# A gated cross-attention and ternary feed-forward layer on one core: operand splitting moved into PSUM, a new hand order, and batches written out

## The chip, the cores and the metric

The kernel runs on one core of one Trainium2 chip. The core has five engines, each with its own instruction queue executed in order: TensorE (PE, matmul), VectorE (DVE), ScalarE (ACT), GpSimd (POOL) and SyncE (SP, which here issues every DMA). They meet only through semaphores. The metric is device time in microseconds, the median over the runs; lower is better.

## The reference, cut to what matters

Eight batches of 512 tokens with 256 channels, 16 heads of 16, and a context of 512 tokens with 128 channels.

```python
q, k, v    = heads(xn @ Wq + bq), heads(xn @ Wk + bk), heads(xn @ Wv + bv)   # xn = layernorm(x)
y          = softmax(causal(q @ k.T / 4)) @ v
qc, kc, vc = heads(xn @ Wcq + bcq), heads(ctx @ Wck + bck), heads(ctx @ Wcv + bcv)
y          = y + softmax(qc @ kc.T / 4) @ vc
x          = x + tanh(g_xattn) * (y @ Wp + bp)
h = bit_linear(layernorm(x), w1)          # activations rounded to 8 bits per token, ternary weights
h = silu(depthwise_conv1d(h, 3 taps) + conv_b)
x = x + tanh(g_ffn) * bit_linear(h, w2)   # the round of h needs each token's largest |h| first
```

## The kernel before

**Units.** One batch is written as 128 units (`ALL`). Each unit holds one `attend`: PE multiplies a 128-column block of keys with up to 512 queries of one head into one of two PSUM slots (`ps_st`), and ACT takes the exponential of the slot into `probs`. A group `g` of 4 heads takes 32 units: 8 steps (4 causal blocks of widths 512, 384, 256 and 128, then 4 context blocks of 512) of 4 heads. After each step PE multiplies the four heads' `probs` with the values (`weigh`, into `ps_y`). `attend` u on PE waits for the exponential of u-2.

**Maxima.** The softmax shift is a true row maximum. For each group, PE computes all scores once more, the other way round, in 27 PSUM banks (`MAX_BANKS`, two slots `ps_max`), DVE reduces each bank to negated maxima, PE turns these (`shift`), ACT and POOL split them into a bf16 part and its remainder, and SP copies the rows into two extra rows of the query stack (`shift_low` on SP), on which the attends of that group wait (`shifts_in`). The 27 banks of a group are laid into a window of units: `w0` to `w3` open the windows of groups 2, 3, 0 of the next batch and 1 of the next batch. `spread_maxima` deals banks to the units of a window by static weights (`WORK`).

**Splitting.** For precision with bf16 matmuls q, k, qc and kc are each split into three bf16 parts, whose products are stacked along the contraction (96 rows). Per batch there are 8 such tiles of 128x512 (4 kinds, 2 halves of the heads). For each, ACT writes the high part (`high`) and the full value (`full`, called `free_projection` in the order), and POOL makes rest, middle and low part with three TENSOR_TENSOR instructions (`rest_of`, lines 586, 588, 590). SP then writes the parts to DRAM (`parts_out`), reads them back as blocks (`blocks`) and copies rows within the stack (`repeats`); each step waits for the one before.

**The order.** Everything else (projections, transposes, layernorm pieces, feed-forward) is placed at a unit by the table `AT` in `plan()`; `put(unit, name, ahead, ...)` places a step, with `ahead` -1 for the previous batch's feed-forward and +1 for the next batch's projections. Every engine walks the same list and emits its own share, so the list fixes the order on each engine, not the time. These steps share three PSUM banks (`misc`), taken in turn.

**Feed-forward.** Eight tiles i of 128x512: PE `hidden`, DVE `unscale`, ACT `mid_tap` and `right_tap`, POOL `add_right`, DVE `left_tap`, ACT `tanh`, DVE `silu`. Two buffers `hid`, so `unscale` i waits for `left_tap` i-2. Then DVE `act_max` (8), PE `peak`, DVE `peak_take`, POOL `rediagonal` (a diagonal of the factors), PE `respread` (ones times that diagonal, which lays the factors along all partitions), POOL `scale` and DVE `round` (8 each), PE `ffn_out`. `diagonal` and `spread` do the same for the first rounding.

**The batch loop.** `run` writes out iterations -1, 0 and 1, puts iterations 2 to 6 in a hardware loop over a register, and writes out 7 and 8. Iteration -1 holds only the first batch's preparation, iteration 8 only the last batch's feed-forward.

```python
    take(iteration(1), 1)
    with eng.Fori(2, B - 1) as b:
        take(plan(), b)
    take(iteration(B - 1), B - 1)
```

Of the kernel before, what the change touches and what calls it, by code (L numbers as in the profile page):

```python
# [54 lines left out]
def width(step):  # L55
# [8 lines left out]

    "w0": 22, "w1": 56, "w2": 86, "w3": 117,

    "weigh": 1,
# [25 lines left out]
FREES = ("norm_copy", "free_projection", "shift_high", "divide", "y_copy", "add_residual", "z_copy", "spread_copy", "unscale", "peak_take",  # L93
# [3 lines left out]
def plan(first=False):  # L97
# [11 lines left out]
    def projection(unit, ahead, half):  # L109
        for n in range(len(KINDS) + 2):  # L110
            at = unit + AT["projection_gap"] * n
            put(at, "project", ahead, half, n)
            put(at + 1, "project_end", ahead, half, n)
            high = at + AT["high_lag"]
            put(high, "high", ahead, half, n)

            put(high + AT["full_lag"] if n < len(KINDS) else at + AT["values_lag"], "free_projection", ahead, half, n)
            put(at + AT["values_lag"], "rest", ahead, half, n)
            if n < len(KINDS):
                put(at + 5, "parts_out", ahead, half, n)  # L120
                put(at + 8, "blocks", ahead, half, n)
                put(at + 11, "repeats", ahead, half, n)

    projection(AT["projection_1"], 1, 1)
    projection(AT["projection_0"], 1, 0)
# [19 lines left out]
    put(AT["quantise"] + 3, "diagonal", -1)  # L145
# [4 lines left out]
    for i in range(NF):  # L150
        at = AT["hidden"] + AT["hidden_gap"] * i
# [64 lines left out]
def spread_maxima(more):  # L216

    load = []
    for unit in range(ALL):
# [5 lines left out]
        for name, _, args in more[unit]:  # L225
            for n in range(2):
                both[n] += WORK.get(name, (0, 0))[n]
            if name == "rest" and args[1] >= len(KINDS):
                both[1] += 3
# [1016 lines left out]
```

## Time and profile before

| | us |
|---|---|
| median of 3 runs | 1415.4 |
| lowest, highest run | 1415.04, 1424.17 |
| span of the profiled execution | 1416.4 |
| busy in it: PE, DVE, ACT, POOL | 1135.9, 1016.2, 782.7, 508.1 |

The profile is of one execution. Busy time counts instructions of an engine that do work; waits, register and branch instructions do not count. A matmul's recorded duration contains the time to drain the array, in which the next one may already run, so a busy PE is not a PE at its peak. The granted clock (PEclk) is the share of the 2.4 GHz that TensorE was given; it has two levels, 1.2 and 2.4 GHz, so 0.5 to 1.0.

### The profile page before, as it was taken

The numbers are of one execution on the slowest core, as the hardware profiler recorded it, in microseconds if no ns is written. First come the engines' busy times: TensorE is split into PE (matmuls) and PEld (weight loads), VectorE is DVE, ScalarE is ACT, GpSimd is POOL, SyncE is SP. The second block draws the span as 40 slices with busy tenths as digits, with TensorE's granted clock in tenths as the row PEclk, the third lists the DMA queues.
The fourth block names the chain that finished last, engine by engine and source line by source line (L and its number), as shares of the span: only waits on it lengthen the run. The fifth ranks groups of instructions, "written<-read, shape, count | busy, mean of one in ns | idle before, by whom it ended". The sixth has DMA issues, their size and how long they took to land.

```text
span 1416.4 us, 22696 instructions
## 1 busy us (share of the span) xinstructions
PE 1135.9 (80%) x6950; PEld 515.3 (36%) x6950; DVE 1016.2 (72%) x2012; ACT 782.7 (55%) x1538; POOL 508.1 (36%) x451
## 2 busy tenths in 40 slices
PE   4388899788988889787897889887897889897622
PEld 2143435333343334343343334433353334432301
DVE  4378575978677884878668884879759785886374
ACT  1034666585556745585456754476555855586240
POOL 6241404261423533162432634144332624232133
PEclk9589999998999999999999989999998998999755
DMA  4543324232160505223060503305051412500000
GB/s 138 123 99 74 79 57 112 61 85 51 37 152 2 135 2 129 61 68 68 30 161 1 133 3 98 93 23 113 17 136 38 102 35 56 110 2 1 16 0 15
DMA packets 82692, 96.12 MB, mean 68 GB/s; under 512 B 10615, under 2 KB 79226, under 8 KB 79482
## 3 DMA queue, kind: packets, MB, share of 16 engines
q1 hardware_dynamic: 82554, 94.43, 27.8%
q8 instruction: 69, 1.13, 0.3%
q14 instruction: 69, 0.57, 0.1%
HBM read 39.35 MB, written 29.36 MB: 49 GB/s over the span
## 4 chain that ended last, share of the span: by engine, by line
PE 43%; DVE 26%; issue 14%; ACT 8%; POOL 4%; DMA 2%; SPq 1%; DVEq 1%; ACTq 0%; POOLq 0%
DVE maxima L869 9%; PE ps_max L1066 9%; PE ps_y L1090 8%; PE ps_st L1108 7%; PE misc L1041 5%; ACT probs L694 3%; DVE act_max L949 3%; PE misc L1210 2%; PE misc L1151 2%; PE misc L1048 2%; DVE act L969 1%; DVE stats L809 1%; DVE taps L938 1%; PE misc L1125 1%; ACT taps L718 1%
## 5 line engine op out<-in xcount | busy, mean ns | idle before, releaser
L694 ACT ACTIVATE probs<-ps_st 128x512 f32<-128x512 f32 (+3 forms) x1024 | 517.3, 518 | 447.0 <-PE ps_st L1108 224.4
L869 DVE TENSOR_REDUCE maxima<-ps_max 128x1 f32<-128x512 f32 (+3 forms) x864 | 555.6, 665 | 279.3 <-PE ps_max L1068 168.5
L1066 PE MATMUL ps_max<-stack_kc,stack_qc 96*128 96x512 bf16 x512 | 216.5, 425 | 71.9 <-DVE maxima L869 64.8
L1090 PE MATMUL ps_y<-probs,val 128*17 128x512 f32 (+3 forms) x2048 | 243.5, 549 | 6.3 <-ACT y_raw L684 4.5
L1108 PE MATMUL ps_st<-stack_qc,stack_kc 98*128 98x512 bf16 x512 | 206.6, 410 | 18.0 <-ACT probs L694 15.6
L1066 PE MATMUL ps_max<-stack_k,stack_q 96*128 96x384 bf16 (+3 forms) x512 | 146.9, 320 | 35.0 <-DVE maxima L869 20.2
L1108 PE MATMUL ps_st<-stack_q,stack_k 98*128 98x256 bf16 (+3 forms) x512 | 160.4, 318 | 17.9 <-ACT probs L694 12.1
L596 POOL TENSOR_TENSOR shifts<-shifts_full,shifts 8x512 bf16<-8x512 f32 x32 | 38.6, 1206 | 323.2 <-ACT shifts_full L675 323.2
L1066 PEld LDWEIGHTS ps_max<-stack_kc,stack_qc 96*128 96x128 bf16 x512 | 51.1, 100 | 218.5 <-DVE maxima L869 169.2
L607 POOL TENSOR_TENSOR taps<-taps,scaled 128x512 f32<-128x512 f32 x64 | 82.2, 1284 | 134.5 <-ACT scaled L723 134.4
L586 POOL TENSOR_TENSOR rest<-rest,parts 128x512 f32<-128x512 f32 x64 | 75.0, 1172 | 124.7 <-ACT rest L667 124.7
L1111 PE MATMUL ps_st<-mask_k,ident_bf 128*128 128x128 bf16 x512 | 116.1, 228 | 0.0
L1068 PE MATMUL ps_max<-mask_q,ident_bf 128*128 128x128 bf16 x512 | 105.0, 230 | 0.0
L1066 PEld LDWEIGHTS ps_max<-stack_k,stack_q 96*128 96x128 bf16 x512 | 52.0, 102 | 135.7 <-DVE maxima L869 71.5
L637 POOL TENSOR_TENSOR scaled<-act,unscale 128x512 f32<-128x512 f32 x64 | 81.7, 1289 | 42.9 <-ACT unscale L733 29.4
L1108 PEld LDWEIGHTS ps_st<-stack_q,stack_k 98*128 98x128 bf16 x512 | 51.7, 101 | 100.0 <-ACT probs L694 65.9
L1108 PEld LDWEIGHTS ps_st<-stack_qc,stack_kc 98*128 98x128 bf16 x512 | 51.7, 101 | 78.8 <-ACT probs L694 52.4
L590 POOL TENSOR_TENSOR parts<-rest,parts 128x512 bf16<-128x512 f32 x64 | 78.1, 1220 | 5.0
L588 POOL TENSOR_TENSOR parts<-rest,zero 128x512 bf16<-128x512 f32 x64 | 72.4, 1131 | 5.0
L938 DVE SCALAR_TENSOR_TENSOR taps<-hid,conv_taps,taps 128x512 f32<-128x512 f32 x64 | 58.5, 914 | 15.4 <-POOL taps L607 15.4
L611 POOL TENSOR_TENSOR diag<-ident,tok 128x512 f32<-128x512 f32 x16 | 20.7, 1291 | 130.5 <-DVE tok L963 78.6
L1111 PEld LDWEIGHTS ps_st<-mask_k,ident_bf 128*128 128x128 bf16 x512 | 52.7, 103 | 38.5 <-issue 18.9
(144 smaller groups left out, 1639.4 us busy)
## 6 DMA issues: line engine op xcount, KB each, us to landing
split_parts<-parts SPq DMA_DIRECT2D x64, 384.0 KB, 3.5
stack_q<-split_parts SPq DMA_DIRECT2D x48, 128.0 KB, 3.5
stack_k<-split_parts SPq DMA_DIRECT2D x48, 128.0 KB, 3.8
stack_qc<-split_parts SPq DMA_DIRECT2D x48, 128.0 KB, 3.9
stack_kc<-split_parts SPq DMA_DIRECT2D x48, 128.0 KB, 3.8
x_in<-in_x_dram SPq DMA_DIRECT2D x8, 512.0 KB, 5.0
stack_q<-stack_q SPq DMA_DIRECT2D x16, 256.0 KB, 3.2
stack_k<-stack_k SPq DMA_DIRECT2D x16, 256.0 KB, 3.3
```

Source lines behind the costliest of these rows:

```text
L586: pool.tensor_tensor(slot, slot, parts[:, n % 2, 0, :], ALU.subtract).then_inc(rest_ready, 1)
L590: pool.tensor_tensor(parts[:, n % 2, 2, :], slot, parts[:, n % 2, 1, :], ALU.subtract).then_inc(low_ready, 1)
L607: pool.tensor_tensor(tap, tap, right[:, i % 2, :], ALU.add).then_inc(two_taps, 1)
L637: pool.tensor_tensor(scaled[:, i % 2, :], act2[:, i, :], rescale[:, :], ALU.mult).then_inc(scaled_ready, 1)
L694: act.activation(probs[:, s % 2, hh, 0:w], ps_st[:, hh % 2, 0:w], ACT.Exp, scale=SCALE).then_inc(probs_ready, 1)
L869: dve.tensor_reduce(maxima[:, g % 2, t, typ * GH + h0:typ * GH + h0 + n], src, AX.X, ALU.max, negate=True).then_inc(max_done, 1)
L938: dve.scalar_tensor_tensor(tap, hid[:, i % 2, 0:T], conv_taps[:, i, 0:1], tap, ALU.mult, ALU.add).then_inc(all_taps, 1)
L1066: mm = pe.matmul(o, q[0:KR, head, t * P:(t + 1) * P], key[0:KR, head, 0:w], start=True, stop=(typ == 1))
L1068: mm = pe.matmul(o[:, w - P:w], ident_bf[:, :], mask_q[:, :], start=False, stop=True)
L1090: mm = pe.matmul(ps_y[32 * hh:32 * hh + D + 1, T - w:T], val[:, typ, j, g * GH + hh, :], probs[:, s % 2, hh, 0:w], start=(j == 0), stop=(j ...
L1108: mm = pe.matmul(o, key[0:KS_ROWS, head, j * P:(j + 1) * P], q[0:KS_ROWS, head, T - w:T], start=True, stop=(typ == 1))
L1111: mm = pe.matmul(o[:, 0:P], ident_bf[:, :], mask_k[:, :], start=False, stop=True)
```

## The change

- The three parts of q/k tiles are all written by ACT from PSUM. Between them PE subtracts the part just written from the PSUM bank, by a matmul of a minus-identity (`minus_bf`) with the part (`less`), accumulating. POOL's three instructions and the tile `rest` are gone.
- The maxima are split before the transpose: POOL makes the bf16 part and remainder on 128x32 elements (`shift_split`), PE transposes both as bf16, ACT copies once (`shift_copy`), SP sends the rows as before.
- `right_tap` is done by POOL (tensor_scalar), not ACT.
- `spread` and `respread` are four transposes of a broadcast column; the two diagonals on POOL are gone.
- The three `misc` banks are given out in the order in which they come free, not in turn.
- The two layernorms have scratch of their own.
- Every number of the order is new, with a list of units for each projection and each hidden tile.
- All batches are written out; no loop is left.

```diff
 AT = {
-    "w0": 22, "w1": 56, "w2": 86, "w3": 117,
...
-    "projection_gap": 3, "high_lag": 2, "full_lag": 1, "values_lag": 3, "projection_1": 122, "projection_0": 57,
-
-    "load": 15, "add_bias": 31, "norm": 35, "norm_turn": 47, "norm_copy_lag": 2,
-
-    "copy_self": 19, "copy_context": 4, "turn_lag": 3, "divide_lag": 2, "shift_lag": 1, "shift_high_lag": 1,
-
-    "y_turn": 13, "y_copy_lag": 2, "combine": 17, "add_lag": 2,
-
-    "ffn_norm": 22, "quantise": 32, "z_turn": 41, "hidden": 44, "hidden_gap": 4, "unscale_lag": 1, "mid_lag": 2,
-    "left_lag": 6, "tanh_lag": 8, "silu_lag": 11, "act_max": 86, "peak_lag": 1, "respread_lag": 2,
-    "round_gap": 2, "round_lag": 1, "ffn_out": 119,
+    'w0': 9,
+    'w1': 55,
+    'w2': 82,
+    'w3': 118,
...
+    'projection_0': [63, 68, 74, 76, 77, 82],
+    'projection_1': [122, 125, 128, 132, 136, 138],
+    'load': 24,
+    'add_bias': 42,
+    'norm': 26,
+    'norm_turn': 48,
...
+    'shift_lag': 3,
+    'shift_copy_lag': 1,
+    'y_turn': 12,
...
+    'ffn_norm': 21,
+    'quantise': 33,
+    'z_turn': 40,
+    'hidden': [45, 49, 53, 57, 61, 65, 69, 73],
+    'unscale_lag': 1,
+    'mid_lag': 4,
+    'left_lag': 6,
+    'tanh_lag': 10,
+    'silu_lag': 12,
+    'act_max': 85,
...
+    'ffn_out': 122,
 }
...
+    def projection(ahead, half):
+        for n, at in enumerate(AT[f"projection_{half}"]):
             put(at, "project", ahead, half, n)
             put(at + 1, "project_end", ahead, half, n)
...
+                for part in range(3):
+                    put(at + AT["high_lag"] + AT["part_gap"] * part, "part", ahead, half, n, part)
+                for part in range(2):
+                    put(at + AT["high_lag"] + AT["part_gap"] * part + AT["less_lag"], "less", ahead, half, n, part)
+                low = at + AT["high_lag"] + 2 * AT["part_gap"]
+                put(low, "free_projection", ahead, half, n)
+                put(low + 1, "parts_out", ahead, half, n)
+                put(low + 4, "blocks", ahead, half, n)
+                put(low + 7, "repeats", ahead, half, n)
+            else:
+                put(at + AT["values_lag"], "values", ahead, half, n)
...
+    for b in range(-1, B + 1):
+        for name, ahead, args in iteration(b):
             if name in todo:
                 todo[name](b + ahead, *args)
-
-    take(iteration(-1), -1)
-    take(iteration(0), 0)
-    take(iteration(1), 1)
-    with eng.Fori(2, B - 1) as b:
-        take(plan(), b)
-    take(iteration(B - 1), B - 1)
-    take(iteration(B), B)
...
+            def shift_split(b, g):
+
+                pool.wait_ge(max_done, b * G * NMAX + (g + 1) * NMAX)
...
+                high, low = (max_parts[:, g % 2, :, part, :] for part in range(2))
+                pool.tensor_copy(high, maxima[:, g % 2, :, :]).then_inc(max_high, 1)
+                pool.wait_ge(max_high, b * G + g + 1)
+                pool.tensor_tensor(low, maxima[:, g % 2, :, :], high, ALU.subtract).then_inc(max_split, 1)
...
+            def right_tap_of(b, i):
+
+                wait_freed(pool, b, "hidden", i)
+                pool.tensor_scalar(right[:, i % 2, :], hid[:, i % 2, 2:T + 2], conv_taps[:, i, 2:3], None, ALU.mult).then_inc(right_tap, 1)
...
+            def part_of(b, half, n, part):
+                nth = b * 2 * len(KINDS) + half * len(KINDS) + n
+                if part == 0:
                     wait_filled(act, b, "project", half, n)
                     wait(act, parts_out[n % 2], (b * len(KINDS) + (half * len(KINDS) + n) // 2) * 16)
...
+                else:
+                    act.wait_ge(part_taken[part - 1], nth + 1)
+                bank, biases = bank_of(b, "project", half, n), bias[KINDS[n]][:, half:half + 1]
+                ins = act.activation(parts[:, n % 2, part, :], bank, ACT.Identity, bias=biases)
...
+            def less(b, half, n, part):
+
+                nth = b * 2 * len(KINDS) + half * len(KINDS) + n
+                pe.wait_ge(part_ready[part], nth + 1)
+                pe.matmul(bank_of(b, "project", half, n), minus_bf[:, :], parts[:, n % 2, part, :], start=False, stop=True,
+                          skip_group_check=True).then_inc(part_taken[part], 1)
...
+            def turn_wide(bank, factors):
+
+                for t in range(NT):
+                    mm = pe.transpose(bank[:, t * P:(t + 1) * P], factors[:, t:t + 1].to_broadcast([P, P]), ident[:, :])
+                return mm
```

## Rows read from the trace of the kernel before

**Rows 1.** The page: shares of the span in the chain that ended last
```profile
PE 43%; DVE 26%; issue 14%; ACT 8%; POOL 4%; DMA 2%; SPq 1%; DVEq 1%; ACTq 0%; POOLq 0%
```
**Rows 2.** Busy time by window (from:to, length; per engine busy us, instructions; clock; DMA; GB/s)
```profile
0.00:85.60 85.60, 44.31 (x145) 19.93 (x146) 37.45 (x71) 11.93 (x19) 33.19 (x35) 0.76 0.43 108
...
225.10:384.70 159.60, 138.90 (x866) 62.79 (x866) 122.76 (x249) 97.73 (x194) 61.84 (x54) 0.93 0.30 72
...
544.90:708.50 163.60, 139.05 (x865) 63.71 (x864) 123.55 (x249) 97.37 (x193) 61.99 (x55) 0.93 0.29 71
...
1329.00:1416.40 87.40, 26.84 (x100) 14.14 (x100) 49.53 (x93) 20.35 (x32) 23.85 (x19) 0.60 0.02 6
```
**Rows 3.** Waits of the whole span: us in total, times, longest us
```profile
PE misc L1041 <- issue: 11.8, 5, 3.0
```
**Rows 4.** Busy time by window again, for seven stretches of batch 1
```profile
225.10:252.60 27.50, 27.27 (x197) 15.56 (x196) 19.01 (x40) 17.07 (x37) 11.02 (x11) 1.00 0.71 161
252.60:281.00 28.40, 21.19 (x133) 8.42 (x130) 26.08 (x83) 13.85 (x30) 7.26 (x8) 0.90 0.23 59
281.00:318.40 37.40, 31.91 (x192) 15.05 (x191) 28.59 (x45) 31.31 (x57) 23.83 (x19) 0.99 0.33 78
318.40:325.00 6.60, 5.14 (x42) 1.98 (x41) 6.16 (x10) 5.06 (x13) 2.15 (x3) 1.00 0.63 148
325.00:360.00 35.00, 29.13 (x174) 11.19 (x172) 29.02 (x49) 17.52 (x36) 8.57 (x8) 0.85 0.13 26
360.00:371.50 11.50, 11.36 (x67) 4.65 (x68) 8.20 (x15) 5.99 (x12) 4.58 (x5) 0.70 0.01 1
371.50:384.70 13.20, 12.88 (x73) 5.94 (x72) 5.70 (x12) 6.94 (x14) 4.43 (x4) 1.00 0.12 41
```
**Rows 5.** Groups by line and shape: count, busy us, mean ns, idle before
```profile
L869 DVE TENSOR_REDUCE maxima<-ps_max 128x1 f32<-128x512 f32 x640 | 422.2, 684 | 163.4 <-PE ps_max L1066 106.2 <-PE ps_max L1068 54.0
...
L607 POOL TENSOR_TENSOR taps<-taps,scaled 128x512 f32<-128x512 f32 x64 | 82.2, 1284 | 134.5 <-ACT scaled L723 134.4
...
L590 POOL TENSOR_TENSOR parts<-rest,parts 128x512 bf16<-128x512 f32 x64 | 78.1, 1220 | 5.0
...
L723 ACT ACTIVATE scaled<-hid,conv_taps 128x512 f32<-128x512 f32 x64 | 46.4, 724 | 0.0
...
L596 POOL TENSOR_TENSOR shifts<-shifts_full,shifts 8x512 bf16<-8x512 f32 x32 | 38.6, 1206 | 323.2 <-ACT shifts_full L675 323.2
...
L661 ACT ACTIVATE parts<-misc,b_k 128x512 bf16<-128x512 f32 x16 | 10.9, 682 | 2.3 <-PE misc L1041 2.3
...
L565 POOL TENSOR_SCALAR_AFFINE_SELECT ident<-ident 128x128 f32<-128x128 f32 x1 | 0.3, 292 | 0.0
```
**Rows 6.** Timeline (start, length, what): bf16 matmuls of 512 columns, two and one
```profile
303.42 0.59 PE L1177 MATMUL misc<-zqT,w1T 128*128 128x512 bf16 x2
...
540.27 0.38 PE L1108 MATMUL ps_st<-stack_qc,stack_kc 98*128 98x512 bf16 x1
```
**Rows 7.** Waits in batch 1 (225.1 to 384.7 us)
```profile
PE ps_st L1108 <- DMA stack_qc<-shifts: 2.4, 1, 2.4
```
**Rows 8.** Timeline of the last feed-forward, after the last attend
```profile
1360.75 0.69 DVE L932 TENSOR_TENSOR hid<-misc,unscale 128x512 f32<-128x512 f32 x1
...
1366.64 0.68 DVE L932 TENSOR_TENSOR hid<-misc,unscale 128x512 f32<-128x512 f32 x1
...
1388.03 1.12 PE L1186 MATMUL misc<-ident,act_max 128*128 128x128 f32 x4 [19.62 <-DVE act_max L949]
...
1390.84 1.04 POOL L611 TENSOR_TENSOR diag<-ident,tok 128x512 f32<-128x512 f32 x1 [12.94 <-DVE tok L963]
1391.93 2.08 PE L1193 MATMUL misc<-diag,ones 128*128 128x512 f32 x2 [2.79 <-POOL diag L611]
```
**Rows 9.** Timeline of the start: the first q tile on its way
```profile
28.35 0.69 ACT L661 ACTIVATE parts<-misc,b_q 128x512 bf16<-128x512 f32 x1 [3.89 <-PE misc L1041]
...
33.33 0.37 SPq L505 DMA_DIRECT2D split_parts<-parts  x1
```

More of the change, by code:

```diff
@@ L91 @@
          "peak", "respread", "ffn_out", "abs_total", "weights_turn")
-FREES = ("norm_copy", "free_projection", "shift_high", "divide", "y_copy", "add_residual", "z_copy", "spread_copy", "unscale", "peak_take",
+FREES = ("norm_copy", "free_projection", "shift_copy", "divide", "y_copy", "add_residual", "z_copy", "spread_copy", "unscale", "peak_take",
          "respread_copy", "result", "abs_mean", "weights_copy")
@@ L150, in plan @@
     for i in range(NF):
-        at = AT["hidden"] + AT["hidden_gap"] * i
+        at = AT["hidden"][i]
         put(at, "hidden", -1, i)
@@ L207 @@
         "y_turn": (2, 0), "norm_turn": (2, 0), "z_turn": (2, 0), "spread": (4, 0), "hidden": (2, 0), "peak": (2, 0),
-        "respread": (4, 0), "ffn_out": (4, 0), "ffn_out_end": (4, 0), "free_projection": (0, 0), "divide": (0, 2),
+        "respread": (4, 0), "ffn_out": (4, 0), "ffn_out_end": (4, 0), "less": (2, 0), "values": (0, 3), "divide": (0, 2),
         "add_residual": (0, 3), "ffn_norm": (0, 1), "norm": (0, 1), "quantise": (0, 3), "unscale": (0, 3),
@@ L243, in spread_maxima, with place_uses @@
     return behind
+PLANS = {first: plan(first) for first in (True, False)}
 def iteration(b):
-    return [step for step in plan(b == 0) if 0 <= b + step[1] < B]
-def number_uses():
-    numbers, freed = {}, set()
+    return [step for step in PLANS[b == 0] if 0 <= b + step[1] < B]
+def place_uses():
+    places, open_banks, turns = {}, list(range(MISC)), [0] * MISC
     for b in range(-1, B + 1):
@@ L857, in maxima_of @@
                 if lo == 0:
-                    if g >= 2:
-                        wait_filled(dve, b, "shift", g - 2)
-                    elif not isinstance(b, int) or b > 0:
-                        wait_filled(dve, b - 1, "shift", g + 2)
+                    wait(dve, max_split, b * G + g - 1)
                 for k in range(lo, hi):
@@ L979, in result @@
                 free(ins, b, "ffn_out", n)
-            run(dve, {"weights": weights, "abs_mean": abs_mean, "weights_copy": weights_copy, "norm": norm, "rest": values, "maxima": maxima_of, "divide": divide,
+            run(dve, {"weights": weights, "abs_mean": abs_mean, "weights_copy": weights_copy, "norm": norm, "values": values, "maxima": maxima_of, "divide": divide,
                       "add_residual": add_residual, "ffn_norm": ffn_norm, "quantise": quantise, "unscale": unscale_of,
@@ L1212, in ffn_out_part @@
                 return mm
-            run(pe, dict(abs_total=abs_total, weights_turn=weights_turn, norm_turn=norm_turn, project=project, project_end=project_end, combine_end=combine_end, maxima=maxima_of, shift=shift, attend=attend,
+            run(pe, dict(abs_total=abs_total, weights_turn=weights_turn, norm_turn=norm_turn, project=project, project_end=project_end, less=less, combine_end=combine_end, maxima=maxima_of, shift=shift, attend=attend,
                          finish=finish, turn=turn, y_turn=y_turn, combine=combine, z_turn=z_turn, spread=spread,
```

184 lines of the change are left out of this document (76 added, 108 removed).

## Prediction

> **What bounds the kernel now.** I read the chain that ended last first. It is led by no single engine: PE 43%, DVE 26%, and 14% is "issue", time in which an engine waited for nothing that the profile shows [rows 1]. So I cut the span into windows at the first exponential of each batch. Four things stand there [rows 2]: 85.6 us before the first attend, 159.6 us for a batch that is written out, 163.6 us for one in the loop, and 87.4 us after the last attend. The busy times of the two kinds of batch are alike (PE 138.9 and 139.1, DVE 122.8 and 123.6), so the loop costs time and no work.
>
> The list of waits says where: the projection matmul of line 1041 waited 11.8 us on "issue" [rows 3]. The waits are five, the longest 3.0. Four of them fall where the loop jumps back, at the end of iterations 2 to 5, and hold nearly all of it; line 1041 is merely the first matmul behind the jump.
>
> Inside batch 1 no engine is full on average, but nearly every stretch has one that is [rows 4]. In units 0 to 24 (27.5 us) PE is busy 27.3. In units 24 to 48 (28.4) it is DVE, 26.1. Units 48 to 72 are the longest, 37.4 us: ACT 31.3, DVE 28.6, PE 31.9, POOL 23.8, chained through taps, parts and banks, so nobody is full and all wait. Units 72 to 80 take 6.6, 80 to 112 35.0 (DVE 29.0), 112 to 120 11.5 (PE 11.4, at a mean clock of 0.70) and 120 to 128 13.2 (PE 12.9). Gain is in moving work out of a full engine's stretch into one where that engine has room.
>
> **The loop.** Written out, the jumps are gone: -12 us. The bounds: 8 us if a third of the wait is made up later by engines that run on, and 16, four times the 4.0 us between 163.6 and 159.6 [rows 2]. I take the waits as they stand. Code that runs straight through is no new thing here: batch 1 is such code and is the faster kind.
>
> **The batch, by stretches.** I count from both orders what moves, and price it by rows.
>
> A bank of maxima costs DVE 0.684 us [rows 5] and PE one 512-column matmul. Two of these take 0.59 us and one 0.38 [rows 6], so one more costs 0.21 to 0.22 in a busy stream. `less` is such a matmul: 16 a batch, 3.5 us of PE in all. Its bounds are 0.21 and, if nothing overlaps it, 0.38.
>
> - *Units 120 to 8.* Banks rise from 12 to 24: DVE gets 8.2 us more, but had 23.5 - 13 = 10 us free. PE gets 12 x 0.22 = 2.6, seven `less` 1.5, the first half of ffn_out about 1, and loses the v projection, about 1.8. PE sets this stretch: +3.5.
> - *Units 8 to 24.* PE receives that v projection and loses three banks and some small steps: +1.5.
> - *Units 24 to 48.* 19 banks become 11, -8 x 0.684 = -5.5 on DVE, which sets it. The two layernorms stay: -5.5.
> - *Units 48 to 72.* Projections start at 63, not 57. POOL loses 3 x about 1.2 us a tile [rows 5] for four tiles here and gains six right taps. ACT loses six right taps (6 x 0.724 = 4.3), two `full` and one shift copy, in sum 7 us: 31.3 becomes 24. What remains is DVE, 28.6 plus one bank. With the idle share that DVE has where it leads (26.1 of 28.4) this gives 31.5: -6.
> - *Units 72 to 80.* Here the moved projections arrive: PE 5 us more than 5.1, so 10.1: +3.5.
> - *Units 80 to 112.* 28 banks become 23, -3.4 on DVE, plus a late silu 0.8: -2.6.
> - *Units 112 to 120.* PE loses the shift and two small steps: -1.
>
> Sum: +3.5 +1.5 -5.5 -6 +3.5 -2.6 -1 = -6.6 us a batch.
>
> **Waits that the change adds.** `less` makes PE wait in order for ACT's part of 0.682 us [rows 5]; behind it stand the attend and its exponential. Where PE is the late one (units 120 to 8) the part is long written. Where it is not, PE had idle time anyway. The bounds are nothing and 0.7 for each of eight in the slack stretches, 5.6; I take 1. Shift rows of group 2 already come late: the attend waited 2.4 us for them [rows 7]. Now shift stands a unit later and the units before are shorter, while POOL's 1.206 [rows 5] and an ACT copy leave the path: from -1 to +3, I take +0.5. The k stack of half 1 must land before group 2's first bank, now at unit 11, not 22; from SP's order I find it just in time, 0 to 3, I take 0.8. In sum +2.3, so a batch gains 4.3. Over eight batches, of which the first has no feed-forward and the last no projections, I count seven: -30 us. With neither wait it would be -46, with all of them at their upper bound +35.
>
> **POOL's new work.** The right tap has one tensor input. Bounds: 0.29 us, the one-input instruction on a quarter of the elements, and 1.28, the two-input add [rows 5]. I take 0.8, between four times 0.29 and the fixed part in it. Eight of these and eight adds are 17 us in 28 units of over 1.2 us, so POOL is not late even at 1.28. The split of the maxima is two instructions on 32 elements, 0.1 to 1.2 [rows 5], hidden under three units of shift lag except at the start.
>
> The GPSIMD Engine Reference of the Trainium skill (section Engine selection) speaks against this edit: elementwise work belongs on VectorE, and a one-input operation on GpSimd runs roughly at line rate, a two-input one about twice as slow. By its one-input measurement, 0.77 us for 512 elements, the sum would not change, and no row here shows a one-input operation of that size.
>
> **The ends.** In the last feed-forward two tiles take 5.9 us, from 1360.75 to 1366.64 [rows 8], by unscale 0.69, mid tap 0.81, right tap 0.71, add 1.28, left tap 0.75, silu. With the right tap beside the mid tap the round is 4.4 to 5.1; four such rounds: -4. The diagonal 1.04 and matmuls 2.08 become one set of transposes like the 1.12 one [rows 8]: -2, and -0.8 for the first spread. At the start the q parts take 28.35 to 33.33 [rows 9]; three parts of 0.69 and two cold `less` need 3.5: -1.5. The shift chain loses a POOL and an ACT instruction, less the split: -1.5. Sum -10, bounds -4 and -14.
>
> **The sum** against the profiled execution: 1416.4 - 12 - 30 - 10 = 1364. Its span is 1.0 over the median, so I forecast **1363**.
>
> **Rivals.** (a) The waits stay small and the balance comes in full: -46 and the other terms at their best, 1416 - 46 - 16 - 14 = 1340. For it: DVE and PE loads are evener in every stretch. Against: two slots in every ring leave little room.
> (b) The new order gains nothing, since the lags of one unit (`values`, `divide`, `add_residual` stand in or right behind the unit of their matmul) let DVE wait in order; only loop and ends pay: 1416 - 12 - 10 = 1394.
> (c) The clock. It fell to a mean of 0.90 in units 24 to 48 and 0.85 in 80 to 112, the stretches in which DVE leads and PE has least to do, and was 0.70 in units 112 to 120, where PE then was full [rows 4]. The new order takes more banks out of just these: units 21 to 36 hold none. If each of two episodes a batch costs 1 us more on coming out of it, 1363 + 15 = 1378.
> TensorE: Matmul & The Clock Gate, of the Trainium skill (section HAM oscillation), describes the same: gaps between matmuls bring the half clock back, and the work after the gap pays. The trace agrees with 0.70 and 11.36 of 11.5 us busy.
> (d) Slower. Every `less` stands between ACT and PE in order, and two of a tile come a unit apart, so exponentials, parts and attends run in single file. 128 of them at 0.75 us (the part, and a handover) are 96 us. It decides from 0.41 us each, the 52 us of gain over 128. For it: ACT was nearly full in units 48 to 72. Against: ACT has lost more than it gets there, and half of the tiles lie where PE is late. Time: 1363 + 96 - 12 already counted = 1447.
>
> **Chances.** My forecast 0.5, with a range of its own of 1348 to 1382; (a) 0.15; (c) 0.13; (b) 0.13; (d) 0.09. Leaving out (d) and the outer edge of (a), the range is 1332 to 1402. A measurement of this kernel can tell about 1% from no change, 14 us: faster than 1401 takes forecast, (a), (c) and most of (b), 0.84; within 1% 0.08; slower 0.08.
>
> **What the profile after would show.** No wait on issue over 2 us at a batch border; written-out batches of about 155 us, all alike; 24 to 48 at about 23 us, 48 to 72 at about 31.5, 120 to 8 at 27; POOL's busy time near 290 us, ACT's near 760; waits of `less` on ACT under 30 us in all; group 2's attend waiting for shift rows under 3 us a batch; a tail of 80 us and a start of 82. I am wrong if 120 to 8 grows by over 6 us, if DVE's waits for PE banks grow in units 48 to 72, or if PE's clock stays at half through units 80 to 120.

## The result and the profile after

The changed kernel takes **1322.4 us** (median; 1320.9 to 1324.7) against 1415.2 (1410.9 to 1424.2) for the kernel before on the same chip, a ratio of 0.9331 with an interval of [0.9300, 0.9362]. The forecast was 1363 with a range of 1332 to 1402: the direction was right, the gain was 93 us and not 52, and the time lies 10 us under the range.

The page's busy times, its row of TensorE's clock (40 slices, tenths of full speed) and the shares of the chain that ended last, beside [rows 1]:

```profile
PE 1098.3 (83%) x7056; PEld 502.7 (38%) x7110; DVE 999.2 (76%) x2012; ACT 774.9 (59%) x1506; POOL 343.7 (26%) x341
...
PEclk9779999999999999999999999999999999997965
...
PE 46%; DVE 34%; DMA 7%; issue 4%; POOL 4%; ACT 3%; SPq 2%; DVEq 0%; POOLq 0%; ACTq 0%
```

"issue" fell from 14% to 4% and ACT from 8% to 3% of the chain; PE and DVE now hold 80% of it. The clock is near full from the fourth slice to the 36th.

The same windows as in [rows 2] and [rows 4], columns as there: the start, batch 1, what follows the last attend, then batch 2 cut at units 0, 8, 24, 48, 72, 80, 112, 120 and 128.

```profile
0.00:88.90 88.90, 48.57 (x158) 21.20 (x161) 38.84 (x73) 15.43 (x23) 16.94 (x23) 0.83 0.47 108
227.00:374.00 147.00, 133.01 (x879) 61.62 (x885) 120.18 (x249) 96.15 (x189) 40.93 (x40) 0.99 0.36 78
1234.90:1319.10 84.20, 21.43 (x103) 12.47 (x104) 48.48 (x93) 15.78 (x24) 33.46 (x25) 0.66 0.03 9
374.00:387.60 13.60, 12.56 (x71) 5.72 (x71) 10.33 (x18) 9.11 (x17) 0.00 (x0) 1.00 0.85 174
387.60:404.40 16.80, 16.67 (x134) 10.50 (x132) 11.22 (x23) 8.85 (x20) 1.12 (x3) 1.00 0.74 161
404.40:428.20 23.80, 18.64 (x121) 7.21 (x122) 20.28 (x79) 12.74 (x28) 3.95 (x6) 0.93 0.09 27
428.20:457.90 29.70, 27.83 (x171) 11.97 (x174) 26.51 (x42) 25.54 (x48) 17.37 (x14) 1.00 0.12 28
457.90:469.50 11.60, 10.46 (x70) 5.42 (x72) 10.48 (x17) 8.30 (x20) 6.78 (x5) 1.00 0.69 137
469.50:498.50 29.00, 25.14 (x183) 10.61 (x183) 26.68 (x46) 18.31 (x39) 6.20 (x7) 1.00 0.46 83
498.50:505.50 7.00, 6.50 (x49) 2.57 (x48) 6.94 (x14) 5.04 (x9) 5.53 (x6) 1.00 0.00 0
505.50:521.10 15.60, 15.13 (x93) 7.53 (x92) 7.73 (x16) 8.24 (x14) 0.00 (x0) 1.00 0.18 61
```

What to see: all steady batches take 146.3 to 147.1 us. In units 48 to 72 PE, DVE and ACT are evenly loaded and PE, at 27.8 of 29.7 us, leads. The half clock is left in one short episode a batch (0.93 in units 24 to 48, 1.00 elsewhere). Set beside [rows 2] the start has grown by 3.3 us, the tail has shrunk by 3.2.

The groups of the operations that the change adds and of the left tap (mean ns of one behind the busy time), then the waits (total, times, longest):

```profile
L611 POOL TENSOR_SCALAR scaled<-hid,conv_taps 128x512 f32<-128x512 f32 x64 | 106.1, 1657 | 75.1 <-DVE hid L918 74.5
L618 POOL TENSOR_TENSOR taps<-taps,scaled 128x512 f32<-128x512 f32 x64 | 81.3, 1270 | 34.3 <-ACT taps L711 28.5
L924 DVE SCALAR_TENSOR_TENSOR taps<-hid,conv_taps,taps 128x512 f32<-128x512 f32 x64 | 55.9, 873 | 15.2 <-POOL taps L618 15.2
L1023 PE MATMUL misc<-parts,minus_bf 128*128 128x512 bf16 x103 | 40.2, 391 | 10.1 <-ACT parts L658 8.7
```

```profile
PEld misc L1023 <- ACT parts L658: 28.9, 50, 2.4
...
PEld ps_st L1102 <- DMA stack_qc<-shifts: 1.8, 3, 1.4
PE ps_st L1102 <- DMA stack_qc<-shifts: 1.1, 1, 1.1
```

### The profile page after: what moved, and what is told of

Read it like the earlier page. It is cut to its first block, busy times and chain, and to the rows that moved or that the text cites. A ratio compares the mean times of both kernels' runs of the same rounds, so it can differ in the third digit from the quotient of the medians.

```text
span 1319.1 us, 19753 instructions
## 1 busy us (share of the span) xinstructions
PE 1098.3 (83%) x7056; PEld 502.7 (38%) x7110; DVE 999.2 (76%) x2012; ACT 774.9 (59%) x1506; POOL 343.7 (26%) x341
## 4 chain that ended last, share of the span: by engine, by line
PE 46%; DVE 34%; DMA 7%; issue 4%; POOL 4%; ACT 3%; SPq 2%; DVEq 0%; POOLq 0%; ACTq 0%
DVE maxima L855 13%; PE ps_max L1059 10%; PE ps_y L1084 9%; PE ps_st L1102 7%; PE misc L1034 5%; DVE act_max L935 4%; PE misc L1208 2%; PE misc L1145 2%; PE misc L1041 2%; DMA split_parts<-parts 2%; DVE act L955 2%; POOL scaled L611 2%; PE ps_max L1061 2%; DMA stack_k<-split_parts 1%; DVE hid L918 1%
## 5 line engine op out<-in xcount | busy, mean ns | idle before, releaser
L855 DVE TENSOR_REDUCE maxima<-ps_max 128x1 f32<-128x512 f32 (+3 forms) x864 | 547.7, 663 | 194.7 <-PE ps_max L1061 112.1
L1059 PE MATMUL ps_max<-stack_kc,stack_qc 96*128 96x512 bf16 x512 | 199.6, 401 | 57.3 <-DVE maxima L855 46.8
L1084 PE MATMUL ps_y<-probs,val 128*17 128x512 f32 (+3 forms) x2048 | 233.4, 528 | 1.8 <-ACT probs L687 1.0
L1102 PE MATMUL ps_st<-stack_qc,stack_kc 98*128 98x512 bf16 x512 | 193.8, 388 | 16.3 <-ACT probs L687 14.0
L625 POOL TENSOR_TENSOR y_self<-y_self,y_ctx 128x256 f32<-128x256 f32 x32 | 23.3, 727 | 541.1 <-DVE y_ctx L869 541.1
L1059 PE MATMUL ps_max<-stack_k,stack_q 96*128 96x384 bf16 (+3 forms) x512 | 139.8, 307 | 26.1 <-DVE maxima L855 17.4
L611 POOL TENSOR_SCALAR scaled<-hid,conv_taps 128x512 f32<-128x512 f32 x64 | 106.1, 1657 | 75.1 <-DVE hid L918 74.5
L618 POOL TENSOR_TENSOR taps<-taps,scaled 128x512 f32<-128x512 f32 x64 | 81.3, 1270 | 34.3 <-ACT taps L711 28.5
L924 DVE SCALAR_TENSOR_TENSOR taps<-hid,conv_taps,taps 128x512 f32<-128x512 f32 x64 | 55.9, 873 | 15.2 <-POOL taps L618 15.2
L929 DVE SCALAR_TENSOR_TENSOR act<-act,taps 128x512 f32<-128x512 f32 x64 | 61.7, 964 | 1.0 <-ACT act L717 0.9
L935 DVE TENSOR_REDUCE act_max<-act 128x64 f32<-128x512 f32 x64 | 61.8, 1029 | 0.3
L1084 PEld LDWEIGHTS ps_y<-probs,val 128*17 128x17 f32 x2048 | 34.2, 96 | 69.5 <-issue 50.4
```

The costliest lines, as they stand in the source:

```text
L611: pool.tensor_scalar(right[:, i % 2, :], hid[:, i % 2, 2:T + 2], conv_taps[:, i, 2:3], None, ALU.mult).then_inc(right_tap, 1)
L618: pool.tensor_tensor(tap, tap, right[:, i % 2, :], ALU.add).then_inc(two_taps, 1)
L855: dve.tensor_reduce(maxima[:, g % 2, t, typ * GH + h0:typ * GH + h0 + n], src, AX.X, ALU.max, negate=True).then_inc(max_done, 1)
L935: dve.tensor_reduce(act_max[:, part], act2[:, :, part].rearrange("p i t -> p t i"), AX.X, ALU.max, apply_absolute_value=True).then_inc(act ...
L1059: mm = pe.matmul(o, q[0:KR, head, t * P:(t + 1) * P], key[0:KR, head, 0:w], start=True, stop=(typ == 1))
L1084: mm = pe.matmul(ps_y[32 * hh:32 * hh + D + 1, T - w:T], val[:, typ, j, g * GH + hh, :], probs[:, s % 2, hh, 0:w], start=(j == 0), stop=(j ...
```

## The experiments

The questions: how much is the loop, the order and each piece of the work; and does the gain over the forecast come from the clock, from balance, or from a wait that the forecast didn't see. "After" is the changed kernel, and its median and the others' stand against 1415 to 1418 for before, measured along with each. Stretches are means over batches 1 to 6. In the waits, PEld and PE name the weight load and the product of the same matmul: where both waited, it is one and the same wait, and the longer one counts.

### The loop alone, and the clock

e1 is before with the batches written out:

```diff
-    with eng.Fori(2, B - 1) as b:
-        take(plan(), b)
+    for b in range(-1, B + 1):   # every batch as straight code
```

> The kernel before with the hardware loop written out and nothing else. If the loop costs only its four jumps, as the prediction counted, 1415 - 12 = 1403 us. If straight code also changes the clock or the register instructions were on the path, under 1395. The granted clock of the whole span stays at 0.90 to 0.91 if the order alone sets it.

Measured: 1396.3 us (1390.1 to 1397.3), ratio 0.9859 [0.9835, 0.9883]: about 20 us less, not 12, and between the two readings. The projection's waits on issue at the jumps [rows 3] are gone, and one of 0.7 us at the start is left. That counterpart, and two of e1's windows (units 80 to 112 and 112 to 120 of batch 2):

```profile
PE misc L1033 <- issue: 0.7, 1, 0.7
```
```profile
482.00:517.00 35.00, 28.40 (x180) 10.86 (x181) 31.08 (x53) 18.11 (x38) 9.96 (x9) 0.93 0.12 24
517.00:527.90 10.90, 10.84 (x69) 4.85 (x69) 7.54 (x15) 5.99 (x11) 4.29 (x4) 0.74 0.01 2
```

Of the 20 us, 11.1 are the waits. For the other 9 there is only a companion: TensorE ran at half clock for 271 us of the span before, and for 239 in e1. e1 is the base for all that follows. Within it the code of batches 1 to 6 is the same and their times are not: 159.8, 157.0, 156.9, 154.9, 157.2 and 157.6 us, with 23.9, 20.5, 17.1, 10.2, 17.1 and 17.1 us at half clock. That is about 0.3 us of time for each us at half clock. In one stretch the clock does set the time. These are units 112 to 120 of batches 5 and 6 in e1, written by the same code:

```profile
987.10:996.90 9.80, 8.81 (x69) 4.47 (x69) 7.99 (x16) 5.88 (x11) 4.72 (x4) 1.00 0.01 3
1142.40:1154.50 12.10, 12.03 (x69) 5.47 (x68) 7.49 (x15) 5.99 (x11) 4.23 (x4) 0.66 0.01 1
```

At 1.00 they take 9.8 us; at 0.66 PE is busy 12.0 of 12.1 us. Is the clock the cause elsewhere too?

e2 is e1 with the score product of an attend done twice (the second overwrites the first), in the units where the clock falls:

```diff
+                if 24 <= unit < 48 or 84 <= unit < 112:
+                    pe.matmul(o, key[...], q[...], start=True, stop=True)
                 mm = pe.matmul(o, key[...], q[...], ...)
```

> The kernel before, written out, with the score matmul of each attend in units 24 to 48 and 84 to 112 issued twice into the same PSUM slot (the second overwrites the first). It only adds PE work, 52 matmuls of up to 0.22 us a batch, about 9 us. Theory C (the half clock, which stands in these stretches, costs the time of the kernel before): the clock stays up, units 80 to 120 get shorter and the kernel is faster than the written-out one, 1360 to 1395 us in spite of more work. Theory O (the order matters by queueing, the clock is a side effect): 1403 to 1440, slower than the written-out one.

Measured: 1402.2 us, ratio 0.9884 [0.9859, 0.9909], in neither range, and some 6 us over e1. The half clock went down from 239 to only 216 us: in units 24 to 48 from 6.4 to 2.8 us a batch, but in 80 to 112, where products were added too, it stayed (4.3 and 4.9). So the run did not bring about the condition of theory C and doesn't say what a full clock alone would bring; it shows that filling gaps with these needless products isn't worth it here.

### Order and work, apart

e3 is after with before's positions; e4 is before, written out, with after's positions (and its order of free banks and separate scratch for the two norms) but all of the old work.

```diff
 # e3, on after; e4 is the reverse, on e1
-    'w0': 9, 'w1': 55, 'w2': 82, 'w3': 118,   (and all other positions)
+    'w0': 22, 'w1': 56, 'w2': 86, 'w3': 117,
```

> The kernel after with the positions of the kernel before (windows, gaps and lags). Theory W (the work taken off POOL and ACT carries the gain): 1340 to 1365 us. Theory O (the new positions carry it): 1385 to 1405, within 15 us of the written-out kernel before.

> The kernel before, written out, with the positions of the kernel after, banks given out as they come free and separate scratch for the two layernorms, but with its old work: q/k parts made by POOL, maxima split after the transpose, right tap on ACT, diagonals on POOL. Theory O: 1330 to 1350 us. Theory W: 1380 to 1405.

Measured: e3 1445.0 us, ratio 1.0220 [1.0178, 1.0262]; e4 1416.7, ratio 0.9998 [0.9975, 1.0021]. Both lie outside all the ranges named. Set against e1's 1396, the new work alone **loses** 49 us and the new order alone loses 20; together they gain 74. Neither can be priced by itself, and the forecast had priced them by themselves.

One thing moves along with the new work in the old order. `spread_maxima` deals the banks of maxima by weights, and `less` has a weight. Laid side by side, the orders of e3 and of e8 (below) hold 39 of a batch's 108 banks up to 4 units away from where e1 and e9 hold them, and 29 instead of 28 in units 80 to 112. No run parts this from the work. In the new order only 2 banks move, by one or two units, between after and e4, e6, e10 or e13.

Units 72 to 112 hold 11.8 of the 14.6 us by which a batch of e4 is longer than one of after (51.9 and 40.1). Why, its timeline there shows (start, length, what, [idle before]). L598, L600 and L602 are the POOL's three instructions of a q or k tile, L619 its sum of the taps:

```profile
495.49 1.16 POOL L598 TENSOR_TENSOR rest<-rest,parts 128x512 f32<-128x512 f32 x1 [0.21 <-ACT rest L679]
...
496.73 1.04 POOL L600 TENSOR_TENSOR parts<-rest,zero 128x512 bf16<-128x512 f32 x1
...
497.85 1.15 POOL L602 TENSOR_TENSOR parts<-rest,parts 128x512 bf16<-128x512 f32 x1
498.96 1.26 POOL L619 TENSOR_TENSOR taps<-taps,scaled 128x512 f32<-128x512 f32 x1
500.25 0.75 DVE L950 SCALAR_TENSOR_TENSOR taps<-hid,conv_taps,taps 128x512 f32<-128x512 f32 x1 [4.58 <-POOL taps L619]
...
501.66 0.61 PE L1078 MATMUL ps_max<-stack_kc,stack_qc 96*128 96x512 bf16 x1 [4.84 <-DVE maxima L881]
```

Read it from the end. PE stands for 4.8 us because DVE hasn't emptied a bank of maxima; DVE stands for 4.6 us in its left tap, with the maxima queued behind; the left tap waits for the POOL's sum, and the POOL is on a tile of kc, 3.4 us long. The new order puts projections and taps into the same units, and the POOL works them off one after the other. Over the whole of e4 the left tap waits 90.8 us for the POOL.

### The minus-identity split, undone and done alone

e6 is after with the parts of q and k made by ACT and POOL as before; e8 and e9 are e3 with the right tap on ACT, with and without the minus-identity split.

```diff
-                pe.matmul(bank_of(b, "project", half, n), minus_bf[:, :], parts[...], start=False, ...)
+                pool.tensor_tensor(slot, slot, parts[:, n % 2, 0, :], ALU.subtract)
+                pool.tensor_tensor(parts[:, n % 2, 1, :], slot, zero[:, :]..., ALU.add)
+                pool.tensor_tensor(parts[:, n % 2, 2, :], slot, parts[:, n % 2, 1, :], ALU.subtract)
```

> The kernel after with the q/k parts made by POOL again (high and full on ACT, three POOL instructions of 1.2 us), no matmul of the minus-identity; order and all else as after. If this split is what the new order needs, most of the distance between new order on old work (1417) and after (1322) comes back: 1390 to 1440 us, with POOL full in units 66 to 84 and DVE waiting for the add of the taps. If the smaller edits carry it: 1325 to 1350.

> The kernel after with the positions of before, as the one that took 1445, but with the right tap on ACT. If the 1.66 us on POOL is what made that one slower than the written-out kernel before (1396), this one takes 1395 to 1410. If the waits of PE for the parts or for the split maxima did it, 1430 to 1450.

> Old positions, right tap on ACT and q/k parts by POOL again; of the change only the early split of the maxima, the wide transposes, the banks in the order in which they come free and the written-out batches are left. The kernel with the same positions and the minus-identity split took 1441. If the split by matmul is what hurts in the old order (PE waits for ACT's parts in order), this one takes 1395 to 1405, like the written-out kernel before (1396). If another of the small edits does it, 1430 to 1445.

Measured: e6 1418.4 us, ratio 0.9998 [0.9979, 1.0018]; e8 1440.8, 1.0150 [1.0126, 1.0173]; e9 1398.8, 0.9865 [0.9822, 0.9908]. e6, e8 and e9 lie in the ranges of their first, second and first reading. So the split is worth 96 us in the new order, and in the old one it costs 42 together with the banks' other places. With POOL still making the parts, the small edits gain nothing in either order (e6 and e4: 1418 and 1417; e9 and e1: 1399 and 1396). In e6 the wait of the left tap, 15.2 us in after, is this:

```profile
DVE taps L931 <- POOL taps L628: 114.4, 33, 6.5
PEld ps_max L1059 <- DMA stack_k<-stack_k: 23.7, 7, 14.8
```

Of the second line 14.8 us are a single wait ahead of batch 0 (6.4 in after) and 6.3 one in batch 0; only the small rest falls at the start of the earlier window of maxima. And what is seen in the old order with the split, first in e8's waits, then in its and in e9's windows of units 80 to 112 of batch 2:

```profile
PEld misc L1022 <- ACT parts L653: 48.3, 59, 3.1
```
```profile
494.60:532.20 37.60, 31.65 (x183) 11.89 (x184) 31.96 (x54) 17.78 (x38) 8.28 (x9) 0.82 0.07 13
```
```profile
491.10:525.60 34.50, 27.96 (x182) 11.02 (x183) 31.01 (x53) 17.60 (x37) 8.22 (x9) 0.93 0.09 15
```

There the products stand close behind parts of a busy ACT, and PE waits 48.3 us for them, not 28.9. In units 80 to 112, which hold no projection, e8 has one bank of maxima more than e9 (DVE 31.96 and 31.01 us) and takes 3 us longer in this batch, 2.4 in the mean, at a lower clock (10.1 and 3.1 us at half clock a batch). So one part of the 42 us is PE's wait and another lies where the split puts no work; how they divide, and what lowers the clock there, is open. This is like the prediction's rival (d), at no more than 42 / 128 = 0.33 us each; it shows in the old order and not in the new.

e10 is e4 with this split and no other new work.

> The kernel before written out, with the changed kernel's positions, its order of free banks and its own scratch for the norm, and of the work only the split of the parts of q and k by the minus-identity matmul; the right tap stays on ACT, the maxima are split over all their columns as before. Without the split this order took 1416.7 us; the changed kernel took 1322.4 us. Theory A (the freed POOL is all that the order needs): 1322 to 1338 us, the POOL's work ahead of DVE's left tap gone, and DVE's wait there under 3 us a batch. Rival B (the order needs the other small edits too, the earlier split of the maxima first): 1345 to 1400 us, with TensorE's idle time ahead of the maxima's product over 10 us a batch.

Measured: 1368.2 us, ratio 0.9662 [0.9623, 0.9701]. Rival B by its time: the split brings 48 us by itself, and 46 more hang on the small edits. The left tap's wait for the POOL falls from e4's 90.8 us to 31.1. B's other sign, PE's idle time ahead of the maxima, tells nothing: PE's weight loads there wait 217.2 us for DVE, and 220.5 in after. The waits of e10 name one that after hardly has (1.8 us there):

```profile
PEld ps_st L1120 <- DMA stack_qc<-shifts: 24.5, 15, 4.2
...
PE ps_st L1120 <- DMA stack_qc<-shifts: 16.7, 9, 3.9
```

The two lines are one wait seen twice, so it is 24.5 us in 15 places and not 41 in 24, as the expectation for e13 below has it. It stands at units 64 and 96, the first attends of groups 2 and 3: the rows of the shifts arrive late, since ACT copies them twice and POOL subtracts (1.2 us) behind the turn, and the new order leaves them less time.

e13 is e10 with the maxima split before they are turned, too:

```diff
-                pool.tensor_tensor(shifts[:, 1, :], shifts_full[:, :], shifts[:, 0, :], ALU.subtract)
+                pool.tensor_copy(high, maxima[:, g % 2, :, :])
+                pool.tensor_tensor(low, maxima[:, g % 2, :, :], high, ALU.subtract)
```

> The new order with the minus-identity split, and now also the maxima split on their 16 columns before they are turned (one copy out of the bank, the rows sent as one step); the right tap stays on ACT and the diagonals stay on the POOL. With the minus-identity split alone this order took 1368.2 us, with all edits 1322.4 us. Theory A (the rows of the shifts come too late in this order when they are split after the turn: the score product waited 41.2 us for them in 24 places): 1322 to 1338 us, and this wait under 5 us. Rival B (the POOL's diagonals and its order, not the shift rows): 1355 to 1370 us, the wait for the shift rows gone or not.

Measured: 1338.9 us, ratio 0.9450 [0.9418, 0.9483], just above A's range, and the wait is all but gone:

```profile
PEld ps_st L1123 <- DMA stack_qc<-shifts: 3.1, 3, 1.8
```

So the early split of the maxima is worth 29 us in this order. The wait shrank by 21 us; what makes up the rest is not shown. The executions of e10 spread over 1361 to 1374 us, so the 29 is good to some 5. The remaining 17 belong to the diagonals and the right tap together.

### Right tap and windows

e5 is after with the right tap back on ACT; e14 leaves it on POOL but writes it as a product of two tensors; e7 is after with before's four windows of maxima.

```diff
 # e14
-                pool.tensor_scalar(right[...], hid[...], conv_taps[:, i, 2:3], None, ALU.mult)
+                pool.tensor_tensor(right[...], hid[...], conv_taps[:, i, 2:3].to_broadcast([P, T]), ALU.mult)
 # e7
-    'w0': 9, 'w1': 55, 'w2': 82, 'w3': 118,
+    'w0': 22, 'w1': 56, 'w2': 86, 'w3': 117,
```

> The kernel after with the right tap on ACT again (0.72 us there, 1.66 us measured on POOL), everything else as after. If each engine's load in units 48 to 72 is what counts, ACT gets 5.8 us a batch more in the stretch where it is at 0.99 of units 48 to 56: 1335 to 1350 us. If the POOL instruction of 1.66 us is the brake (DVE waits in order for the add behind it), 1300 to 1320 us.

> The changed kernel with the POOL's right tap written as a product of two tensors (the second one the factor's column, repeated over the row) in place of the product with a column as scalar; the same sum of work. The scalar form took 1657 ns for 128x512 on average, the POOL's sums of two tensors 1270 ns. Theory A (the form of the instruction sets its time): about 1270 ns each, POOL's busy time down by some 25 us, the kernel's time within 5 us of the changed one's, 1317 to 1327 us. Rival B (the shifted rows read, or the place in the kernel, set it): 1600 ns or more as before.

> The kernel after with only the four windows of the maxima back at 22, 56, 86 and 117 (after: 9, 55, 82, 118). By the prediction's count, 12 more banks in units 120 to 8 and 8 fewer in 24 to 48 are the heart of the new order: 1350 to 1375 us, with the half clock back in units 24 to 48 and 80 to 120. If the windows matter little: under 1335.

Measured: e5 1325.9 us, ratio 0.9346 [0.9315, 0.9377], between its two ranges, so the right tap's place is worth nothing that can be measured. e5 and e13 differ by the diagonals and by the 2 banks named above, so some 13 of the 17 us go to the diagonals. e7 1344.5, ratio 0.9491 [0.9461, 0.9521], also between its ranges: the windows, with the steps of the shifts that hang on them, are worth 22 us. The half clock rises from 3.4 to 8.0 us a batch. Its units 24 to 48 and 80 to 112 of batch 2, beside 23.8 and 29.0 in after:

```profile
403.10:430.50 27.40, 20.86 (x141) 8.81 (x143) 23.95 (x84) 13.36 (x29) 4.01 (x6) 0.94 0.18 52
471.50:504.30 32.80, 28.35 (x188) 12.19 (x181) 29.16 (x50) 18.19 (x38) 6.20 (x7) 0.90 0.41 74
```

e14 1317.7, ratio 0.9299 [0.9269, 0.9329]: 4.6 us under after, with intervals that overlap, and the lowest of all. Theory A on the form: the instruction fell to 1157 ns, and POOL's busy time from 343.7 to 313.9 us. But see DVE's left tap (min/median/max ns), which ran beside it, in after and then in e14:

```profile
L611 POOL TENSOR_SCALAR scaled<-hid,conv_taps x64: 1555/1562/2001, 280.7 to 1280.9; 128x512 f32<-128x512 f32 x64
L924 DVE SCALAR_TENSOR_TENSOR taps<-hid,conv_taps,taps x64: 733/807/1175, 284.8 to 1284.0; 128x512 f32<-128x512 f32 x64
```
```profile
L611 POOL TENSOR_TENSOR scaled<-hid,conv_taps x64: 1033/1040/1492, 278.8 to 1273.8; 128x512 f32<-128x512 f32 x64
L924 DVE SCALAR_TENSOR_TENSOR taps<-hid,conv_taps,taps x64: 734/1142/1511, 282.9 to 1277.0; 128x512 f32<-128x512 f32 x64
```

DVE gives back part of what POOL gains: its two products of a tile take 2.00 us in e14 and 1.84 in after (means).

### The start

e11 is after with the first group's shift steps and first four attends pulled forward before batch 0; e12 is e11 with every second right tap on ACT.

```diff
+    first = [("attend", 0, (0, 0, hh)) for hh in range(GH)]
+    steps[last_maxima_of_group_0 + 1:...] = shift_split, shift, shift_copy, shift_rows
+    steps[at_part_of_half_1:...] = first
```

> The kernel after with the steps before the first attend in another order: the first shift right behind the last maxima of group 0, and the first four attends ahead of the second part of the first tile of half 1. In the kernel after the first exponential starts at 88.9 us, behind three matmuls of the minus-identity that wait for ACT. Expected: first exponential at 84 to 85 us and 3 to 5 us off the whole, 1317 to 1319. If the first batch is bound by the stacks of half 1, which come later now, nothing: 1321 to 1323.

> As the one before, and the right taps shared out: even tiles on POOL (1.66 us), odd ones on ACT (0.72 us). DVE waited 15 us in all for the adds behind POOL's taps. If neither engine is the brake in units 48 to 80, as the run with all taps on ACT (1326) says, the same as the one before within 3 us; if both ends of the trade were each a little too much, 5 to 8 us less, 1310 to 1314.

Measured: 1325.9 us (ratio 0.9363 [0.9332, 0.9394]) and 1325.0 (0.9359 [0.9329, 0.9388]). The first exponential came at 85.5 us and not 88.9, but batch 0 took 143.8 and not 138.1. The work that had stood ahead of it merely stood behind it. Neither of e11's ranges was met; e12 stayed within 3 us of e11, its first reading. Neither run is faster than after.

## Why the prediction was wrong

In spans, the 97.3 us between 1416.4 and 1319.1 are: loop 28.0 (to e1's 1388.4; that execution was its kernel's fastest, 6 us below the median, so 20 is the better figure), batches 72, ends +2.4 against e1. Forecast were 12, 30 and 10. Step by step:

| stretch of a batch, us | forecast change | e1 | after | change |
|---|---|---|---|---|
| units 120 to 8 | +3.5 | 21.9 | 29.2 | +7.3 |
| 8 to 24 | +1.5 | 17.1 | 16.8 | -0.3 |
| 24 to 48 | -5.5 | 28.5 | 23.8 | -4.7 |
| 48 to 72 | -6.0 | 37.3 | 29.7 | -7.6 |
| 72 to 80 | +3.5 | 6.8 | 11.6 | +4.8 |
| 80 to 112 | -2.6 | 34.9 | 28.5 | -6.4 |
| 112 to 120 | -1.0 | 10.8 | 7.1 | -3.7 |
| waits added | +2.3 | | | within these |
| sum | -4.3 | 157.2 | 146.6 | -10.6 |

- **The batch term failed, and in it units 80 to 120 most**: -10.6 a batch and not -4.3, 72 us and not 30, which alone carries the time out of the range. In units 80 to 120 it was -10.1 measured, -3.6 forecast. The prediction counted banks (28 less 5, times 0.684) and left DVE's idle share and the clock as they were. DVE's busy time in units 80 to 112 fell by 4.4 (31.0 to 26.6), so 1.8 more than counted, the time in which it idled from 3.9 to 1.9 us, and 112 to 120, which stood at a clock of 0.70 [rows 4], now runs at 1.00. There e1 itself took 9.8 us at full clock, so of the 3.7 us gained about 1 is the clock and 2.7 is PE's work moved away, for which the forecast had 1. Half clock fell from 17.6 us a batch to 3.4. By e1's own 0.3 us for each that would be 4 us a batch; outside units 112 to 120 this is a correlation, which e2 could not turn into a cause.
- **Units 120 to 8 failed the other way**: +7.3 against e1, where +3.5 was forecast. PE sets them, as the prediction said, but in batch 2 its busy time rose from 21.6 to 27.7 us (12.56 and 15.13 above), by 6.1 and not by the 3.3 counted. Against e1 this is over the 6 us that the prediction named as a sign of being wrong.
- **The waits term failed, and the shift rows had the wrong sign**: +0.5 a batch was charged, and the wait nearly went away. In e1 it was

```profile
PEld ps_st L1100 <- DMA stack_qc<-shifts: 21.0, 9, 4.7
```

  and in after 1.8 us, so -2.4 a batch. `less` waited more than the 1 us a batch that was charged: its total on ACT, 28.9 us, stayed just under the 30 named, and 10.0 of it lie ahead of the first attend, 3.2 in units 120 to 8, where PE is late, and 15.8 in units 60 to 90. What that wait adds to a batch no run shows by itself. For the k stack of half 1 PE never waited at the new window of group 2, where 0.8 was charged. With the stretches as forecast and no waits, the sum would be 1348.
- **The loop term was right in kind and too small**, 20 us and not 12, outside its bounds of 8 and 16. The waits on issue were all of its sum; 9 us more went with them, and no run shows their cause.
- **The ends failed, nearly to nothing** (-10 forecast, 0 against [rows 2]). The tail gave 3.2, not 6.8. The diagonals' -2 came (L1186's start to the end of L1193 was 5.98 us [rows 8], now 3.9), but the taps' -4 did not:

```profile
1266.16 1.56 POOL L611 TENSOR_SCALAR scaled<-hid,conv_taps 128x512 f32<-128x512 f32 x1
...
1266.22 1.17 DVE L924 SCALAR_TENSOR_TENSOR taps<-hid,conv_taps,taps 128x512 f32<-128x512 f32 x1 [0.99 <-POOL taps L618]
...
1267.87 1.27 POOL L618 TENSOR_TENSOR taps<-taps,scaled 128x512 f32<-128x512 f32 x1
...
1269.11 1.57 POOL L611 TENSOR_SCALAR scaled<-hid,conv_taps 128x512 f32<-128x512 f32 x1
```

  A tile takes 2.95 us, exactly as before (5.9 for two). POOL now paces it: 1.56 and 1.27 in a row, with gaps. The forecast took the new tap as 0.8, and POOL's busy time as 290 us; 64 x (1.66 - 0.8) = 55 is the whole gap to 343.7. In the batch that cost nothing that e5 could measure; here it ate the term. But a shorter tap alone doesn't bring the term either. In e14, with a tap of 1.04 us, the tail is 86.6 us from the last exponential's end and not 83.7, and two tiles take 7.05 us:

```profile
1262.80 1.04 POOL L611 TENSOR_TENSOR scaled<-hid,conv_taps 128x512 f32<-128x512 f32 x1
...
1266.73 1.48 POOL L611 TENSOR_TENSOR scaled<-hid,conv_taps 128x512 f32<-128x512 f32 x1 [1.23 <-DVE hid L918]
...
1269.85 1.03 POOL L611 TENSOR_TENSOR scaled<-hid,conv_taps 128x512 f32<-128x512 f32 x1
```

  The products of DVE and POOL that stand side by side there take up to 1.75 and 1.53 us each. The forecast had both at the times that they take alone.
- **The start had the wrong sign**: -3 forecast, +3.3 measured. The q parts did leave earlier (32.21 and not 33.33 [rows 9]), but the k stack landed when it did before, and the first attend now stands behind products of the next half that wait for ACT (e11 took that away and won nothing, so the sum of start and batch 0 is what counts):

```profile
84.80 0.10 PEld L1023 LDWEIGHTS misc<-parts,minus_bf 128*128 128x128 bf16 x1 [0.75 <-ACT parts L658]
...
88.94 0.60 ACT L687 ACTIVATE probs<-ps_st 128x512 f32<-128x512 f32 x1 [0.45 <-PE ps_st L1105]
```

- **What was right**: four of seven stretches within 1.8 us, 23.8 us for units 24 to 48 (23 named), ACT's 775 us (760), and no wait on issue at a batch border. Steady batches are all alike, but at 147 and not 155. That the loop term and the ends term missed by 8 and 10 us in opposite ways is luck.
- **The rivals.** (a), full balance at 1340, was the nearest, and still 18 us off. (c) had the clock's sign wrong: taking banks of maxima out of the lean stretches did not starve PE, because these got shorter by more than PE's work did. In units 80 to 112 PE is busy 25.1 of 29.0 us, in e1 28.4 of 35.0, and e7, which puts banks back, has more half clock, not less. (b) and (d) have a likeness with one half of the change missing: e4 gains nothing from the order, as (b) said and worse, but what its trace shows is POOL's queue, not the short lags that (b) named; e8 waits as (d) said.

The deeper fault is the form of the sum. It added one price for the order, one for the split and nothing for the split of the maxima, which it called "hidden". The 2 x 2 of e9, e8, e6 and after says otherwise: 1399, 1441, 1418, 1322 (the first two with the right tap on ACT, the others on POOL, where e5 makes the difference 3.5 us). The order pays only with a POOL free of q and k parts and with shift rows that leave early (29 us, e13).

## What to carry to other kernels

When new positions and new work come together, ask of each small edit what the new order would do without it: which in-order queue would then stand in front of whom, as POOL's 3.4 us tile stood in front of DVE's tap. Add to a sum by busy times the idle share and the clock that will change with them, or at least widen the range on that side. Price an engine's unseen instruction by the nearest one of the same size on that engine (here 1.2 us, which was still short of 1.66), not by scaling up a small one, and let it run beside its neighbours: two that are short alone can be long together. Before a positions-only run is read, look whether the dealing of other work has moved with them.

## What the hardware showed

- **POOL's product with a column as scalar is slower than its product of two tensors**: 1657 ns against 1157 for the same 128x512 f32, with the column repeated over the row as the second tensor (means of after and e14; the medians are 1562 and 1040). The GPSIMD Engine Reference of the Trainium skill (section Engine selection), cited in the prediction, has one-input operations roughly at line rate and two-input ones about twice as slow as on VectorE; these runs show the opposite order, and the measurement decides.
- **DVE slows beside POOL.** The left tap takes 733 to 751 ns with POOL idle and up to 1175 beside L611 (1511 in e14); its mean is 763 in e5, 873 in after, 1061 in e14. With the second product on DVE (769, 964 and 934) the right tap on POOL costs DVE 0.3 us a tile in after and 0.46 in e14. Reductions out of a bank took 680 ns with or without POOL, and so did `unscale` (L918, one input in a bank and one in SBUF). But `round` (L955, one input, in SBUF) took 0.42 us with POOL idle and up to 1.48 beside it. The Trainium skill's page SBUF — State Buffer (section Who interferes with whom) says that a DVE instruction with two inputs in SBUF contends with one of GpSimd that reads SBUF, and that one with at most one such input doesn't, outside the two-port modes, which a tensor_scalar like `round` can enter. The trace agrees for the taps, `unscale` and the reductions; in which mode `round` ran, no run shows.
- **A jump back of the loop costs TensorE 2.5 to 3.0 us of waiting on issue** (four jumps, 11.1 us in all [rows 3]). Writing the loop out gave 20 us; the cause of the other 9 is not shown.
- **What half clock costs where PE is full**: the same code in e1's units 112 to 120 took 9.8 us at a granted clock of 1.00 and 12.1 at 0.66.
